# Setup of a fused cross-attention and expert kernel in a new order: load order, key copies on two engines, POOL's order, and TensorE's attention loop in two parts

## The chip, the cores and the metric

The kernel runs on one core of one Trainium2 chip. The metric is the device time of one execution in microseconds, as the median of the runs of a kernel. Engines are called PE (TensorE), DVE (VectorE), ACT (ScalarE), POOL (GpSimd) and SP (SyncE, which only issues DMAs here).

## The reference, cut to what matters

```python
def block(x, ctx, mask):                       # x (2,1024,256), ctx (2,64,256), mask (2,1024,64)
    n = layernorm(x)
    q, k, v = n @ Wq.T + bq, ctx @ Wk.T + bk, ctx @ Wv.T + bv     # 16 heads of 16
    s = where(mask == 0, -1e9, q_h @ k_h.T / sqrt(16))            # per head
    x = x + (concat_h(softmax(s) @ v_h) @ Wo.T + bo)
    f = layernorm(x)
    a = f @ P_w.T
    C1, C2, C3 = (top3_softmax(a @ U.T) for U in (U1, U2, U3))    # 12 experts, 3 chosen
    h = gelu(sum_e C1[:, e] * (f @ W1[e].T))
    return x + sum_e C2[:, e] * (h @ W2[e].T) + C3 @ b2
```

Everything is float32. All twelve experts are multiplied densely, in products that are split into a high and a low part.

## The kernel before, in words

The 2 x 1024 rows are 16 tiles of 128 rows (`T` = 16, `TPB` = 8 for each batch). The program is written by hand for each engine, with semaphores; nothing reorders it. Each engine does its own list in order, so what stands ahead of an instruction on its engine holds it as much as its own waits do.

The work falls into three stages. **Setup** (the first 35 us or so) loads the weights, projects the context to keys and values, and builds the operands that all tiles use. **Attention** goes through the tiles in a software pipeline: in one pass `attention(t)` PE computes the scores of tile t+1, transposes the probabilities of tile t, makes the queries of tile t+2, weighs the values of tile t and projects the output of tile t-1; then `transpose_x(t + 3)`. DVE takes maxima, subtracts, normalises (`normalise1`, L602) and makes low parts (`q_low`, L625); ACT copies, makes high parts and exponentials; POOL computes the inverse deviations and adds the output bias, and during the passes POOL and ACT split twelve chunks of expert weights into a high and a low part (`split_weights`, L366 and L534). **Experts** follows: for each tile two layers of expert products on PE (`expert_pairs`, L920), summed by DVE (L815).

What the scores need, and who makes it in setup:

- `kt` (L676, DVE): the projected keys of both batches, bias added and scaled. `kt_h` (L679, DVE) is its high part and `kt_l` (L681, DVE) the low rest.
- `kt_hh` (L503, ACT): four copies of halves of `kt`, so that both groups of heads have their keys in the upper and the lower 64 partitions. Group 0 is taken from the first 64 partitions of `kt`, group 1 from the last 64. They count `kt_hh_set` up to 4.
- `kbd_l` (`place_low_keys`, L200) and `kbd_hh` (`place_high_keys`, L192): the keys of one batch laid out block-diagonally over the heads, 1024 columns, by a multiplication with a 0/1 pattern. For batch 0 POOL places the low keys and DVE the high ones. For batch 1 POOL places both.
- `mask_bias` (`mask_keys`, L208): the mask as an additive term in bfloat16, by DVE for batch 0 and by POOL for batch 1.
- `q_hl` (high by ACT at L461, low by DVE at L625): query halves, packed so that one matmul takes a high and a low part.

PE starts with `keys_project(0)`, once the key weights (`k_in`) and both the context and the bias `bk` (`ctx_in`, two DMAs on ACT's queue) have landed; then come `transpose_x(0)`, `keys_project(1)`, `queries(0)`, `transpose_x(1)`, `values_project(0)` and `scores(0, 0)`. SP issues the loads of x and the weights in one queue, x tile 0 first. After `attention(1)` PE waits for batch 1's keys and mask (`kbd_set` 3, `mask_set` 1) and enters one loop over t = 2 to 12 (L1111), in which the batch `t // TPB` is worked out from the loop's register: the addresses of `kbd_hh`, `kbd_l` and `v_ext` then come from registers.

POOL's list in setup, from `setup_dve` 5 (L375) to L389: the low keys of batch 0; the inverse deviation of tile 2; two output biases; the low keys of batch 1; `attention(3)`; the high keys of batch 1; `wo_l` (L386, the low part of the output weights); `attention(4)`; the mask of batch 1. Here POOL's `attention(t)` is the inverse deviation of tile t (L355 and L357) and the output bias of tile t-1 (L361).

## Time and profile before

| | us |
|---|---|
| median of 3 runs (411.24 to 412.81) | 412.53 |
| the profiled execution, its own time | 412.67 |
| its span, first to last instruction | 410.9 |
| PE busy (share of the span) | 392.6 (96%) |
| DVE busy | 341.1 (83%) |
| ACT busy | 115.8 (28%) |
| POOL busy | 110.9 (27%) |
| mean granted clock of PE | 0.988 |

A time in brackets behind a row is how long the engine had stood idle before that row, with what released it. A row that starts a little ahead of the end of the row before it on the same engine is normal.

### The profile page before, as it was taken

The page shows a single profiled execution, that of the slowest core. Times are in us where ns is not written, and L with a number is a line of the kernel's source. Part 1 is how long each engine was busy: PE and PEld are TensorE (multiplying, and loading weights), DVE is VectorE, ACT ScalarE, POOL GpSimd, SP SyncE. Part 2 cuts the span into 40 slices and gives each one's busy share as a digit, 9 for nine tenths or more (in the row PEclk, how much of TensorE's full clock was granted, in tenths as well). Part 3 has the DMA queues.
Part 4 walks back from the last instruction along what each step waited for, and adds up shares of the span by engine and source line. Part 5 has one row for each costly group of instructions (what it writes and reads, how often), then busy time and mean ns, then how long its engine had stood idle before and what let it go on. Part 6 is the DMA issues. An engine that isn't in the chain of part 4 may idle for free.

```text
span 410.9 us, 7824 instructions
## 1 busy us (share of the span) xinstructions
PE 392.6 (96%) x2132; PEld 333.4 (81%) x2132; DVE 341.1 (83%) x1036; ACT 115.8 (28%) x263; POOL 110.9 (27%) x165
## 2 busy tenths in 40 slices
PE   4699999999989999999999999999999999999996
PEld 4479889898878788888888888888888888888884
DVE  3788898898895889798898978989788898888875
ACT  3467888888921211010101101011010101101000
POOL 5462647466540211202022020211202022020200
PEclk9889999999989999999999999999999999999999
DMA  7900131222000000000000000000000000000000
GB/s 228 331 0 3 52 102 54 99 87 66 2 0 2 1 2 14 13 0 13 0 13 0 13 13 0 13 0 13 13 0 13 0 13 3 10 13 0 14 0 26
DMA packets 8612, 12.71 MB, mean 31 GB/s; under 512 B 1076, under 2 KB 5016, under 8 KB 8472
## 3 DMA queue, kind: packets, MB, share of 16 engines
q1 hardware_dynamic: 8040, 12.44, 9.2%
q10 hardware_dynamic: 560, 0.13, 0.1%
q8 instruction: 5, 0.08, 0.1%
q14 instruction: 7, 0.06, 0.0%
HBM read 10.47 MB, written 2.10 MB: 31 GB/s over the span
## 4 chain that ended last, share of the span: by engine, by line
PE 87%; DVE 4%; issue 3%; ACT 3%; POOL 1%; DMA 1%; ACTq 0%; POOLq 0%; DVEq 0%
PE banks L920 67%; PE banks L997 4%; PE banks L987 3%; PE banks L962 2%; PE banks L972 2%; PE banks L975 2%; PE banks L977 2%; PE banks L1035 1%; DVE q_hl L625 1%; DMA bk_sb<-in_bk_dram 1%; PE banks L1043 1%; PE banks L1025 1%; ACT w_h L534 1%; PE banks L1008 1%; POOL w_l L366 1%
## 5 line engine op out<-in xcount | busy, mean ns | idle before, releaser
L815 DVE SCALAR_TENSOR_TENSOR s_d<-banks,c_cur,s_d 128x256 f32<-128x256 f32 x165 | 72.6, 479 | 25.2 <-PE banks L920 22.2
L920 PE MATMUL banks<-w_h,xf_h 128*128 128x512 f32 x204 | 81.8, 401 | 0.0
L920 PE MATMUL banks<-w_l,xf_h 128*128 128x512 f32 x204 | 80.3, 394 | 0.0
L920 PE MATMUL banks<-w_h,xf_l 128*128 128x512 f32 x204 | 80.2, 393 | 0.0
L406 POOL TENSOR_TENSOR top_e<-euler,top_d 128x9 f32<-128x9 f32 x16 | 28.9, 1806 | 183.2 <-DVE top_d L765 183.2
L920 PE MATMUL banks<-w_h,h_h 128*128 128x512 f32 x180 | 73.0, 406 | 0.0
L920 PE MATMUL banks<-w_l,h_h 128*128 128x512 f32 x180 | 70.5, 392 | 0.0
L920 PE MATMUL banks<-w_h,h_l 128*128 128x512 f32 x180 | 70.1, 390 | 0.0
L815 DVE SCALAR_TENSOR_TENSOR sum<-banks,c_new,sum 128x256 f32<-128x256 f32 x160 | 66.2, 478 | 3.1 <-PE banks L920 3.1
L561 ACT ACTIVATE h_h<-banks 128x256 fp32r<-128x256 f32 x15 | 5.8, 384 | 153.8 <-PE banks L1043 153.8
L920 PEld LDWEIGHTS banks<-w_l,xf_h 128*128 128x128 f32 x204 | 38.7, 190 | 8.4
L920 PEld LDWEIGHTS banks<-w_h,xf_l 128*128 128x128 f32 x204 | 38.8, 190 | 7.4
L920 PEld LDWEIGHTS banks<-w_h,xf_h 128*128 128x128 f32 x204 | 38.7, 190 | 7.5
L920 PEld LDWEIGHTS banks<-w_l,h_h 128*128 128x128 f32 x180 | 33.8, 188 | 7.6
L920 PEld LDWEIGHTS banks<-w_h,h_l 128*128 128x128 f32 x180 | 33.9, 189 | 6.2
L920 PEld LDWEIGHTS banks<-w_h,h_h 128*128 128x128 f32 x180 | 33.9, 188 | 6.0
L366 POOL TENSOR_TENSOR w_l<-stage,w_h 128x1024 f32 (+1 forms) x12 | 28.8, 2397 | 32.6 <-ACT w_h L534 32.6
L997 PE MATMUL banks<-v_ext,prob_t 128*128 (+1 forms) x256 | 30.1, 273 | 0.5 <-ACT prob_t L476 0.5
L997 PEld LDWEIGHTS banks<-v_ext,prob_t 128*128 128x128 f32 x256 | 29.9, 192 | 0.7 <-issue 0.7
L571 ACT ACTIVATE xn_t<-xn 128x256 f32<-128x256 f32 x16 | 6.7, 419 | 77.3 <-DVE xn L820 77.3
L631 DVE TENSOR_REDUCE s_max<-banks 128x16 f32<-128x1024 f32 x16 | 19.6, 1224 | 7.8 <-PE banks L977 7.8
L476 ACT ACTIVATE prob_t<-banks 128x512 f32<-128x512 f32 x32 | 17.4, 594 | 19.0 <-PE banks L987 19.0
(126 smaller groups left out, 624.3 us busy)
## 6 DMA issues: line engine op xcount, KB each, us to landing
stage<-in_w_t_dram SPq DMA_DIRECT2D x12, 512.0 KB, 3.6
out_dram<-x_all SPq DMA_DIRECT2D x16, 128.0 KB, 1.9
x_all<-in_x_dram SPq DMA_DIRECT2D x1, 1024.0 KB, 7.3
x_all<-in_x_dram SPq DMA_DIRECT2D x1, 768.0 KB, 7.9
mask_all<-in_mask_dram SPq DMA_DIRECT2D x2, 256.0 KB, 5.0
x_all<-in_x_dram SPq DMA_DIRECT2D x2, 128.0 KB, 3.8
wk_sb<-in_wk_t_dram SPq DMA_DIRECT2D x1, 256.0 KB, 3.7
wq_sb<-in_wq_t_dram SPq DMA_DIRECT2D x1, 256.0 KB, 4.5
```

The costliest lines, as they stand in the source:

```text
L366: pool.tensor_tensor(w_l[:, n, :, :], stage[:, slot, :, :], w_h[:, n, :, :].bitcast(F32), ALU.subtract).then_inc(w_split, 1)
L406: pool.tensor_tensor(top_e[:, :], euler[:, :], top_d[:, :, :].rearrange("p r k -> p (r k)"), ALU.pow).then_inc(e_ready, 1)
L476: nc.scalar.activation(prob_t[:, j:j + HP // 2, :], ps_pt[:, j:j + HP // 2, :], ACT.Copy).then_inc(pt_copied, 1)
L631: dve.tensor_reduce(s_max[:, :], ps_s, AX_X, ALU.max).then_inc(s_maxed, 1)
L815: dve.scalar_tensor_tensor(out=sums[e % 2][:, :], in0=product, scalar=weights[:, e:e + 1], in1=sums[e % 2][:, :], op0=ALU.mult, op1=ALU.ad ...
L920: ins = pe.matmul(dst, a(c), b(c), start=(i == 0), stop=(i == len(terms) - 1))
L962: ins = pe.matmul(ps_q[:, m, :], wq_sb[:, c, m * P:(m + 1) * P], xn_t[:, c, :], start=(c == 0), stop=(c == C - 1))
L972: pe.matmul(banks[:, c, :].rearrange("p (h k) -> p h k", k=KEYS), ident_b[:, :], mask_bias[:, t, :].unsqueeze(1).to_broadcast([P, HPC, KEY ...
L975: pe.matmul(banks[:, c, group * HPG * KEYS:(group + 1) * HPG * KEYS], q_hl[:, c, group, :], kbd_hh[:, b, c, group, :, :].rearrange("p h k ...
L977: ins = pe.matmul(banks[:, c, :], q_h[:, c, :], kbd_l[:, b, c, :, :].rearrange("p h k -> p (h k)"), start=False, stop=True)
L987: ins = pe.transpose(ps_pt[:, j, :], prob[:, 2 * j:2 * j + 2, :].rearrange("p h k -> p (h k)"), ident[:, :])
L997: ins = pe.matmul(ps_v[:, j * 2 * VW:(j + 1) * 2 * VW], prob_t[:, j, :], v_ext[:, b, j, :], start=True, stop=True)
```

## The change: what it does

1. SP issues the key weights ahead of x tile 0.
2. PE does both key projections ahead of the first transposes of x.
3. Of the four packed key copies `kt_hh`, ACT keeps the two of group 0; DVE makes the two of group 1, right behind `kt_l`.
4. On DVE the mask of batch 0 comes ahead of the high placement.
5. On POOL the two placements of batch 1 move back: `wo_l` comes first, then the low keys, then `attention(4)`, then the high keys and the mask.
6. PE's loop is parted: t = 2 to 6 with batch 0, then the waits for batch 1's keys and mask, then t = 7 written out, then t = 8 to 12 with batch 1. The batch is a constant in each part.

```diff
@@ SP
+            sp.dma_start(wk_sb[:, :, :], rows(wk_t)).then_inc(k_in, 16)
             sp.dma_start(x_all[:, 0:1, :], x_dram[0][:, 0:1, :]).then_inc(x_in[0], 16)
-            sp.dma_start(wk_sb[:, :, :], rows(wk_t)).then_inc(k_in, 16)
             sp.dma_start(wq_sb[:, :, :], rows(wq_t)).then_inc(q_in, 16)
@@ POOL
             add_output_bias(1)
-            place_low_keys(pool, 1, kbd_set)
             attention(3)
-            pool.wait_ge(kt_hh_set, 4)
-            place_high_keys(pool, 1, kbd_set)
             pool.wait_ge(wo_hi, 1)
             pool.tensor_tensor(wo_l[:, :, :], wo_sb[:, :, :], wo_h[:, :, :].bitcast(F32),
                                ALU.subtract).then_inc(wo_lo, 1)
+            place_low_keys(pool, 1, kbd_set)
             attention(4)
+            pool.wait_ge(kt_hh_set, 4)
+            place_high_keys(pool, 1, kbd_set)
             mask_keys(pool, 1, mask_set)
@@ ACT
-            for group in range(2):
-                for half in range(2):
-                    nc.scalar.activation(kt_hh[half * HALF:(half + 1) * HALF, :, group, :].bitcast(F32R),
-                                         kt[group * HALF:(group + 1) * HALF, :, :], ACT.Copy).then_inc(kt_hh_set, 1)
+            for half in range(2):
+                nc.scalar.activation(kt_hh[half * HALF:(half + 1) * HALF, :, 0, :].bitcast(F32R),
+                                     kt[0:HALF, :, :], ACT.Copy).then_inc(kt_hh_set, 1)
@@ DVE
             dve.tensor_tensor(kt_l[:, :, :], kt[:, :, :], kt_h[:, :, :], ALU.subtract).then_inc(setup_dve, 1)
+            for half in range(2):
+                dve.tensor_copy(kt_hh[half * HALF:(half + 1) * HALF, :, 1, :].bitcast(F32R),
+                                kt[HALF:P, :, :]).then_inc(kt_hh_set, 1)
             normalise1(1)
+            mask_keys(dve, 0, setup_dve)
             dve.wait_ge(consts_set, 11)
             dve.wait_ge(kt_hh_set, 4)
             place_high_keys(dve, 0, setup_dve)
-            mask_keys(dve, 0, setup_dve)
             q_low(0)
@@ PE
             keys_project(0)
+            keys_project(1)
             pe.wait_ge(consts_set, 8)
             transpose_x(0)
-            keys_project(1)
@@ PE, attention
             attention(1, 0, 0)
             transpose_x(4)
+            pe.wait_ge(setup_dve, SETUP)
+            with pe.Fori(2, TPB - 1) as t:
+                attention(t, 0, 0)
+                transpose_x(t + 3)
             pe.wait_ge(kbd_set, 3)
             pe.wait_ge(mask_set, 1)
-            pe.wait_ge(setup_dve, SETUP)
-            with pe.Fori(2, T - 3) as t:
-                attention(t, t // TPB, (t + 1) // TPB)
+            attention(TPB - 1, 0, 1)
+            transpose_x(TPB + 2)
+            with pe.Fori(TPB, T - 3) as t:
+                attention(t, 1, 1)
                 transpose_x(t + 3)
```

How the lists of the engines look at three places, before and after. Line numbers behind the edits differ by one to seven between the two.

DVE in setup, from the keys to the first low part of a query (`kt` the keys, `kbd_hh` the placed high keys, `q_hl` the query halves), before:

```order
L676 TENSOR_SCALAR kt<-banks,bk_sb 128x128 x2
L679 CAST kt_h<-kt 128x256
L681 TENSOR_TENSOR kt_l<-kt,kt_h 128x256
L602 TENSOR_SCALAR xn<-x_all,mean_var,rstd 128x256
L192 TENSOR_TENSOR kbd_hh<-kt_hh,head_in 128x1024
L208 TENSOR_SCALAR mask_bias<-mask_all 128x512
L625 TENSOR_TENSOR q_hl<-q,q_hl 64x2x128 x2
```

The same place on DVE after the change:

```order
L675 TENSOR_SCALAR kt<-banks,bk_sb 128x128 x2
L678 CAST kt_h<-kt 128x256
L680 TENSOR_TENSOR kt_l<-kt,kt_h 128x256
L682 CAST kt_hh<-kt 64x2x128 x2
L601 TENSOR_SCALAR xn<-x_all,mean_var,rstd 128x256
L208 TENSOR_SCALAR mask_bias<-mask_all 128x512
L192 TENSOR_TENSOR kbd_hh<-kt_hh,head_in 128x1024
L624 TENSOR_TENSOR q_hl<-q,q_hl 64x2x128 x2
```

Two casts are new between the low keys and the normalisation of tile 1, and the mask and the placement have changed places.

POOL in setup, from the output biases of tiles 0 and 1 to the mask of batch 1 (`kbd_l` and `kbd_hh` the placed keys, `var_eps` and `rstd` an inverse deviation, `x_all` an output bias), before:

```order
L361 TENSOR_TENSOR x_all<-x_all,bo_sb 128x256 x2
L200 TENSOR_TENSOR kbd_l<-kt_l,head_of 128x1024
L355 TENSOR_TENSOR var_eps<-mean_var,eps 128x1
L357 TENSOR_TENSOR rstd<-var_eps,minus_half 128x1
L361 TENSOR_TENSOR x_all<-x_all,bo_sb 128x256
L192 TENSOR_TENSOR kbd_hh<-kt_hh,head_in 128x1024
L386 TENSOR_TENSOR wo_l<-wo_sb,wo_h 128x512
L355 TENSOR_TENSOR var_eps<-mean_var,eps 128x1
L357 TENSOR_TENSOR rstd<-var_eps,minus_half 128x1
L361 TENSOR_TENSOR x_all<-x_all,bo_sb 128x256
L208 TENSOR_SCALAR mask_bias<-mask_all 128x512
```

The same place on POOL after the change:

```order
L361 TENSOR_TENSOR x_all<-x_all,bo_sb 128x256 x2
L355 TENSOR_TENSOR var_eps<-mean_var,eps 128x1
L357 TENSOR_TENSOR rstd<-var_eps,minus_half 128x1
L361 TENSOR_TENSOR x_all<-x_all,bo_sb 128x256
L383 TENSOR_TENSOR wo_l<-wo_sb,wo_h 128x512
L200 TENSOR_TENSOR kbd_l<-kt_l,head_of 128x1024
L355 TENSOR_TENSOR var_eps<-mean_var,eps 128x1
L357 TENSOR_TENSOR rstd<-var_eps,minus_half 128x1
L361 TENSOR_TENSOR x_all<-x_all,bo_sb 128x256
L192 TENSOR_TENSOR kbd_hh<-kt_hh,head_in 128x1024
L208 TENSOR_SCALAR mask_bias<-mask_all 128x512
```

The low placement has moved behind the weights' low part, the high placement from ahead of it to just ahead of the mask.

PE at the head of the attention loop, the scores of the first half of the heads (`kbd_hh` and `kbd_l` the placed keys; ISA and REGISTER_ALU rows work out values and addresses), before:

```order
L1111 UNCONDITIONAL_BRANCH
L1111 ISA
L970 REGISTER_ALU
L972 ISA
L972 MATMUL banks<-mask_bias,ident_b 128x512
L975 ISA
L975 MATMUL banks<-kbd_hh,q_hl 128x256
L975 ISA
L975 MATMUL banks<-kbd_hh,q_hl 128x256
L977 REGISTER_ALU
L977 MATMUL banks<-kbd_l,q_h 128x512
```

The same place on PE after the change:

```order
L1111 UNCONDITIONAL_BRANCH
L1111 ISA
L972 REGISTER_ALU
L974 ISA
L974 MATMUL banks<-mask_bias,ident_b 128x512
L977 MATMUL banks<-kbd_hh,q_hl 128x256 x2
L979 MATMUL banks<-kbd_l,q_h 128x512
```

The rows ahead of the first matmul are the same; those between it and the matmuls with keys are gone, as are those ahead of each matmul with `v_ext` further down the loop.

## Rows read from the trace of the kernel before

**Rows 1.** The page, chain that ended last: shares of the span by engine.

```profile
PE 87%; DVE 4%; issue 3%; ACT 3%; POOL 1%; DMA 1%; ACTq 0%; POOLq 0%; DVEq 0%
```

**Rows 2.** Timeline, all engines, 0 to 7: start, duration, engine, line, operation.

```profile
1.26 0.42 SPq L287 DMA_DIRECT2D wk_sb<-in_wk_t_dram  x1
...
3.83 0.43 DVE L595 BATCH_NORM_STATS2 bn<-x_all 128x6 f32<-128x256 f32 x1 [3.83 <-DMA x_all<-in_x_dram]
...
5.29 1.19 PE L928 MATMUL banks<-ctx_sb,wk_sb 128*128 128x128 f32 x4 [5.29 <-DMA bk_sb<-in_bk_dram]
...
6.76 0.43 DVE L595 BATCH_NORM_STATS2 bn<-x_all 128x6 f32<-128x256 f32 x1 [0.54 <-DMA x_all<-in_x_dram]
```

**Rows 3.** DMA issues: tile, queue, count, KB each, us from issue to landing.

```profile
wk_sb<-in_wk_t_dram SPq DMA_DIRECT2D x1, 256.0 KB, 3.7
```

**Rows 4.** Chain that ended last, in order of time: start, us, what.

```profile
1.30 3.85 DMA bk_sb<-in_bk_dram
...
6.48 0.43 PE banks L953 x2
```

**Rows 5.** Timeline, all engines, 7 to 14.

```profile
7.80 0.61 DVE L676 TENSOR_SCALAR kt<-banks,bk_sb 128x128 f32<-128x128 f32 x2 [0.39 <-PE banks L928]
...
8.44 0.29 DVE L679 CAST kt_h<-kt 128x256 fp32r<-128x256 f32 x1
...
9.11 0.41 DVE L602 TENSOR_SCALAR xn<-x_all,mean_var,rstd 128x256 f32<-128x256 f32 x1
9.28 2.00 POOL L200 TENSOR_TENSOR kbd_l<-kt_l,head_of 128x1024 fp32r<-128x1024 f32 x1 [0.96 <-DVE kt_l L681]
...
10.28 2.08 DVE L192 TENSOR_TENSOR kbd_hh<-kt_hh,head_in 128x1024 fp32r<-128x1024 f32 x1 [0.76 <-ACT kt_hh L503]
...
10.86 0.85 ACT L461 ACTIVATE q_hl<-q 64x256 fp32r<-64x256 f32 x2
...
12.72 0.85 DVE L625 TENSOR_TENSOR q_hl<-q,q_hl 64x256 fp32r<-64x256 f32 x2
...
13.83 0.58 PE L972 MATMUL banks<-mask_bias,ident_b 128*128 128x512 bf16 x1 [2.87 <-DVE q_hl L625]
```

**Rows 6.** Timeline, all engines, 16 to 26.

```profile
16.49 1.90 POOL L200 TENSOR_TENSOR kbd_l<-kt_l,head_of 128x1024 fp32r<-128x1024 f32 x1
...
17.87 0.67 DVE L602 TENSOR_SCALAR xn<-x_all,mean_var,rstd 128x256 f32<-128x256 f32 x1
...
18.46 1.21 DVE L637 TENSOR_TENSOR s_d<-banks,s_max 128x1024 f32<-128x1024 f32 x1
...
24.64 1.26 POOL L386 TENSOR_TENSOR wo_l<-wo_sb,wo_h 128x512 fp32r<-128x512 f32 x1
24.69 1.37 DVE L602 TENSOR_SCALAR xn<-x_all,mean_var,rstd 128x256 f32<-128x256 f32 x1
```

**Rows 7.** Timeline, 26 to 35, around the entry of PE's attention loop.

```profile
26.99 0.61 PE L972 MATMUL banks<-mask_bias,ident_b 128*128 128x512 bf16 x1 [0.45 <-DVE q_hl L625]
...
30.16 1.94 POOL L208 TENSOR_SCALAR mask_bias<-mask_all 128x512 bf16<-128x512 int32 x1
...
32.60 0.40 DVE L602 TENSOR_SCALAR xn<-x_all,mean_var,rstd 128x256 f32<-128x256 f32 x1
...
33.64 0.85 DVE L625 TENSOR_TENSOR q_hl<-q,q_hl 64x256 fp32r<-64x256 f32 x2 [0.64 <-ACT q_hl L461]
...
34.74 0.39 PE L972 MATMUL banks<-mask_bias,ident_b 128*128 x1
```

**Rows 8.** Stretches, PE alone: length, busy (instructions), granted clock, DMA share, GB/s.

```profile
13.83:16.61 2.78, 2.78 (x10) 0.50 1.00 396
20.62:22.02 1.40, 1.40 (x9) 1.00 0.00 0
41.16:42.60 1.44, 1.44 (x9) 1.00 0.00 0
26.99:30.79 3.80, 3.80 (x17) 0.57 0.00 0
```

## The prediction, made before the changed kernel had run

> **What bounds the kernel now.** I read the page's chain of waits first. It gives TensorE 87% of the span, DVE 4% and a DMA 1% [rows 1]: after setup the kernel is TensorE's, so a setup that ends earlier or later moves the end by about as much. Every edit lies in the first 35 us or in the attention loop, so I read the start next, all engines in order of time. The reader should see three things there.
>
> First, what TensorE waits for. Its first matmul at 5.29 is released by the small `bk` load, issued at 1.30 on ACT's queue and landed at 5.15; the key weights, issued at 1.26, land 3.7 us later at 4.96 [rows 2 to 4]. x tile 0, first on SP's queue, has DVE running at 3.83.
>
> Second, the path from the keys to the first scores. DVE starts `kt` at 7.80 and ends the low part of query 0 at 13.57; TensorE starts `scores(0)` at 13.83 after 2.87 us idle [rows 5]. In between POOL places the low keys (9.28, 2.00 us, to 11.28) and DVE places the high keys (10.28, 2.08 us, to 12.36). The same 1024 columns take DVE 1.21 us when one operand is a PSUM bank [rows 6]. So DVE's placement, released by ACT's key copies at 10.28, did little until POOL's ended: 12.36 is 1.08 after 11.28. **What holds the first scores is the access that DVE and POOL share, not ACT's copies.**
>
> Third, DVE's 0.41 us normalisation shows the same. At 17.87 it takes 0.67 and ends 0.15 after POOL's low-key placement; at 24.69 it takes 1.37 and ends 0.16 after POOL's `wo_l`; at 9.11, begun ahead of POOL's operation, it takes 0.41 [rows 5, 6].
>
> The sum below is against the profiled execution: 412.67 us, its span of 410.9 and 1.8 around it. It stands 0.14 over the median of 412.53.
>
> **Key weights first on SP's queue.** TensorE gains nothing at its start, since `bk` still lands at about 5.15. Both key projections now run ahead of the transposes, which had taken 0.43 us between them [rows 4], so the keys can be ready 0.43 earlier. The price is x tile 0: behind the weights it lands when they did, 1.16 later (4.96 against about 3.80). DVE does statistics, normalisation and statistics of tile 1 before `kt`, in order, with 0.54 and 0.39 us idle in that stretch [rows 2, 5]: 0.93 absorbed, 0.23 left. So `kt` starts between 0.43 earlier (tile not late) and 0.23 later. I take +0.2, since the weights' own landing is the nearest row. The Trainium skill's page DMA: Bandwidth & Descriptors, section Bandwidth, gives a fabric ceiling of 435 GB/s, by which the 256 KB of weights ahead of the tile would cost an estimated 0.60 us, the slack would cover it and this term would be near -0.36. The rows show 226 GB/s for that stretch (256 KB in 1.16 us), so I stay with them.
>
> **Two key copies from ACT to DVE, mask ahead of the placement.** Taken from ACT, the two copies free nothing that waits: DVE's placement was held to 11.28 anyway. ACT's high parts of query 0 ended at 11.71 [rows 5]; a tile 1.16 later brings them to 12.9 at most, and DVE asks for them at 13.4 by the count below. Put on DVE, each is a cast like `kt_h`'s, 0.29 us, and the first stands right behind `kt_l`, where the normalisation at 9.11 stood, 0.17 ahead of POOL's 2.00 us placement [rows 5]. So the first gets in ahead of POOL, as the normalisation did. The second and the normalisation of tile 1 then stand behind POOL, and behind them the mask and the high placement. From POOL's end to the low part of query 0 there were 1.44 us (11.28 to 12.72). Now there are the second copy's rest 0.15, the normalisation 0.33, the mask 0.34 and a placement of 1.2: 2.0 us. **+0.56.** Bounds: 0 if both copies and the normalisation get in ahead of POOL, +1.1 if nothing of two copies (0.58), the normalisation (0.41), the mask (0.34) and the placement (1.2) hides beside POOL. Another order changes little: POOL's 2.00 and DVE's work need the access one after the other. The mask runs near 11.9, where before it ran from 12.36, so its own load is asked for hardly earlier.
>
> **POOL's order.** The second low placement leaves 16.49 to 18.39, so the normalisation at 17.87 is free: 0.41 in place of 0.67, **-0.26** (bounds -0.26 and 0), on the path through the scores' subtraction. POOL then runs `wo_l` (1.26) and that low placement (1.90) where it ran the high placement, of the same 1024 columns, and `wo_l` [rows 6]. The two together end at the same time, so the normalisation at 24.69 waits until about 26.06 again: **0** (bounds -0.96, if it slips between the two, and +0.05). Last, the high placement comes after attention(4) and pushes POOL's mask of batch 1 from 30.16 to 32.05, its end from 32.10 to 34.0. The normalisation of tile 4, free at 32.60 before, ends 0.15 after that, 34.15. DVE's low part of query 3 had started at 33.64, when ACT was ready; it starts near 34.15: **+0.5** for `scores(3)`, which began at 34.74 [rows 7] (bounds 0 and +0.6). `wo_l` comes 1.9 us earlier, and nothing waited for it.
>
> **TensorE's loop parted.** It removes no wait: the last operation of batch 1's setup ended at 32.10, the loop began at 34.74. What it can save is address work: with fixed batch the loop drops the instructions ahead of each key and value matmul. Scores with their first part to the probabilities' transposes take 1.44 us in the loop, 1.40 written out [rows 8]. Over eleven passes that is 0.44 at most; the loop's path goes through POOL's and DVE's work in between, so I take part of it and a little for the pass that now stands written out: **-0.3** (bounds -0.9, twice that, and 0). The entry of a second loop is priced at nothing: the first was entered at 34.74, 0.25 after query 3's low part, a gap like that ahead of `scores(0)` (13.57 to 13.83).
>
> Sum: 0.2 + 0.56 - 0.26 + 0 + 0.5 - 0.3 = +0.70, so 413.4 on the profiled execution and, less 0.14, **413.2 us**.
>
> **Rivals.**
> - *The setup does what its order suggests.* The tile is not late (-0.43) and the copies get in ahead of POOL (0): -0.43 - 0.26 + 0.5 - 0.3 = -0.49, or 412.0 on the median. For it: DVE's idle 0.93, and the normalisation that did get in at 9.11. Against: 1.16 us for the weights' landing, and POOL's start only 0.17 behind DVE's.
> - *TensorE keeps its clock.* `scores(0)` ran at a granted clock of 0.50, the 1.2 GHz level, after 2.87 us idle, and took 2.78 us; the same scores at 1.00, the 2.4 GHz level, took 1.40 to the next work [rows 8]. The transposes and value products of the first tile now stand later in that idle stretch and break it up. If the clock holds, it gives back 1.38: about 411.8. Against: those are 1.5 us of work in over 4 us. The Trainium skill's page TensorE: Matmul & The Clock Gate, Part 1, says that the gate's watch does not start over with a kernel, by which the low stretches would fall differently from one execution to the next; one profiled execution cannot show that.
> - *Slower: a further low stretch.* The 0.5 us that the mask of batch 1 adds leaves TensorE idle right at the loop's entry, behind value products. At 26.99 TensorE came from a pause of 0.45 [rows 7], and the granted clock of the 3.80 us behind it is 0.57, for the most part the lower level [rows 8]. If it falls here too, `scores(3)` costs 1.38 more, and the 3.80 at half the rate 1.9 at most; I take 1.5: 413.2 + 1.5 = 414.7. It decides if the granted clock from 35 to 38.5 reads 0.50. Against: in the loop `scores` ran at 1.00 [rows 8].
>
> **How the numbers follow.** The forecast has 0.60 (its own range 412.3 to 413.9), the first rival 0.20, the clock kept 0.10, the further low stretch 0.10. A measurement of this kernel can tell about 0.5% from no change, 2.06 us: below 410.5 or above 414.6. Below needs the first two rivals together and a little more: 0.04. Above is most of the third: 0.08. The rest, 0.88, is no change. The range takes in both faster cases with 0.4 below them, and above it stops just short of the slower one, whose 0.10 is what it leaves out with the ends of the others: 411.4 to 414.6.
>
> **What would show it.** Right: TensorE's first matmul still near 5.3; DVE's first statistics near 4.9 and `kt` near 8.0; one DVE copy of the keys, or the normalisation behind it, stretched to end 0.15 after POOL's low placement; `scores(0)` near 14.5; the normalisation of tile 2 at 0.41, that of tile 3 still above 1.2, that of tile 4 stretched to POOL's mask. Wrong: `scores(0)` at or before 13.8; tile 4's normalisation at 0.41; or a difference that arises in the loop's passes, in place of the first 36 us.

## The result, and the profile after

The changed kernel takes **410.41 us** (median of 22 runs, 408.56 to 412.40). Timed beside it on the same chip, the kernel before takes 411.34 (22 runs, 409.89 to 412.88). The ratio is **0.9968 [0.9953, 0.9984]**: faster by 0.32%. That is less than the 0.5% named in the prediction, but with this many runs the interval tells it from no change. The forecast of 413.2 was wrong. 410.41 lies under its range, and the difference has the other sign: -0.93 us where +0.70 was worked out. The ratio on record is not the quotient of the two medians (that would be 0.9977). The times lie in steps, as shown below, and a median of such times can jump from one step to the next, so verdicts here go by the ratio and its interval.

The profiled execution of the change takes 409.95 us with a span of 408.2, so 2.7 less than the span of 410.9 before. How much of that comes from the edits, and how much from the execution that the profiler happened to catch, is the question of the experiments.

The chain of waits gives TensorE a smaller share than before [rows 1]:

```profile
PE 82%; DVE 5%; issue 5%; ACT 4%; POOL 2%; DMA 1%; ACTq 0%; POOLq 0%; DVEq 0%; SPq 0%
```

The start, on the timeline of all engines from 0 to 7 (start, duration, engine, line, operation), with the landing of the key weights as the view of DMA issues has it (the last column is us from issue to landing):

```profile
0.80 0.44 SPq L286 DMA_DIRECT2D wk_sb<-in_wk_t_dram  x1
...
1.33 0.48 ACTq L439 DMA_DIRECT2D bk_sb<-in_bk_dram  x1
...
4.46 0.43 DVE L594 BATCH_NORM_STATS2 bn<-x_all 128x6 f32<-128x256 f32 x1 [4.46 <-DMA x_all<-in_x_dram]
...
4.76 2.04 PE L930 MATMUL banks<-ctx_sb,wk_sb 128*128 128x128 f32 x8 [4.76 <-DMA bk_sb<-in_bk_dram]
```

```profile
wk_sb<-in_wk_t_dram SPq DMA_DIRECT2D x1, 256.0 KB, 3.1
```

The weights land 3.1 us behind their issue instead of 3.7 [rows 3], and `bk`, issued at 1.33, has TensorE going at 4.76 instead of 5.29 [rows 2, 4]. x tile 0 has DVE going at 4.46, 0.63 later than before.

From the keys to the first scores, all engines, 7 to 14:

```profile
7.33 0.58 DVE L675 TENSOR_SCALAR kt<-banks,bk_sb 128x128 f32<-128x128 f32 x2
...
8.73 2.20 DVE L682 CAST kt_hh<-kt 64x256 fp32r<-64x256 f32 x2
8.78 2.00 POOL L200 TENSOR_TENSOR kbd_l<-kt_l,head_of 128x1024 fp32r<-128x1024 f32 x1 [0.46 <-DVE kt_l L680]
...
10.96 0.41 DVE L601 TENSOR_SCALAR xn<-x_all,mean_var,rstd 128x256 f32<-128x256 f32 x1
11.29 0.42 DVE L208 TENSOR_SCALAR mask_bias<-mask_all 128x512 bf16<-128x512 int32 x1
...
11.43 0.69 PE L955 MATMUL banks<-ident,xn 128*128 128x128 f32 x2 [1.48 <-DVE xn L601]
...
11.62 1.22 DVE L192 TENSOR_TENSOR kbd_hh<-kt_hh,head_in 128x1024 fp32r<-128x1024 f32 x1
...
11.91 1.91 PE L938 MATMUL banks<-wv_sb,ctx_dup 128*128 128x256 f32 x4
...
12.87 0.85 DVE L624 TENSOR_TENSOR q_hl<-q,q_hl 64x256 fp32r<-64x256 f32 x2
...
13.98 0.58 PE L974 MATMUL banks<-mask_bias,ident_b 128*128 128x512 bf16 x1 [0.16 <-issue]
```

These rows answer [rows 5]. `kt`, the keys, starts 0.47 earlier. The two key copies on DVE take 2.20 us together, and the second ends 0.15 after POOL's low placement (10.93 and 10.78). So the normalisation of tile 1 moves from 9.11 to 10.96, TensorE waits 1.48 us for it, and its value products now end at 13.8, just ahead of the scores: the 2.87 us of idle time in front of `scores(0)` are gone.

DVE from 15 to 25, the first maximum and the normalisations of tiles 2 and 3 [rows 6]; then POOL, DVE and TensorE at the loop's entry, 29 to 33 [rows 7]:

```profile
15.93 1.23 DVE L630 TENSOR_REDUCE s_max<-banks 128x16 f32<-128x1024 f32 x1 [1.00 <-PE banks L979]
17.19 0.41 DVE L601 TENSOR_SCALAR xn<-x_all,mean_var,rstd 128x256 f32<-128x256 f32 x1
...
23.73 1.41 DVE L601 TENSOR_SCALAR xn<-x_all,mean_var,rstd 128x256 f32<-128x256 f32 x1
```

```profile
29.13 1.89 POOL L192 TENSOR_TENSOR kbd_hh<-kt_hh,head_in 128x1024 fp32r<-128x1024 f32 x1
...
30.62 0.54 DVE L601 TENSOR_SCALAR xn<-x_all,mean_var,rstd 128x256 f32<-128x256 f32 x1
31.11 1.94 POOL L208 TENSOR_SCALAR mask_bias<-mask_all 128x512 bf16<-128x512 int32 x1
...
31.20 1.22 DVE L624 TENSOR_TENSOR q_hl<-q,q_hl 64x256 fp32r<-64x256 f32 x2
...
32.68 0.39 PE L974 MATMUL banks<-mask_bias,ident_b 128*128 x1 [0.33 <-DVE q_hl L624]
```

The normalisation of tile 2 is free (0.41), that of tile 3 isn't (1.41). That of tile 4 starts under POOL's high placement and ends 0.14 after it, beside the start of POOL's mask (31.11); the mask then stretches DVE's low part of query 3 from 0.85 to 1.22 us.

TensorE's stretches (length, busy time with instructions, granted clock) [rows 8]:

```profile
13.98:15.93 1.95, 1.95 (x10) 1.00 0.97 387
26.08:27.50 1.42, 1.42 (x9) 1.00 0.00 0
102.83:122.47 19.64, 17.47 (x118) 0.91 0.00 1
```

From `scores(0)` to the first maximum it takes 1.95 us instead of 2.78. `scores(2)`, which ran in a stretch of 0.57 before, runs at the upper level, 2.4 GHz. A stretch at the lower level is left behind 117, at the end of attention, as there was one before.

```profile
7.55 1.97 PE L962 MATMUL banks<-xn_t,wq_sb 128*128 128x128 f32 x8
...
9.93 1.03 PE L936 MATMUL banks<-wv_sb,ctx_dup 128*128 128x256 f32 x4
```

```profile
13.98 0.58 PE L974 MATMUL banks<-mask_bias,ident_b 128*128 128x512 bf16 x1 [0.16 <-issue]
...
15.04 0.39 PE L974 MATMUL banks<-mask_bias,ident_b 128*128 128x512 bf16 x1
```

The four value products take 1.03 us behind the rise at 9.80, and 1.91 in the change, where they run ahead of the rise. In the change's `scores(0)` the same mask product takes 0.58 us ahead of 14.82 and 0.39 behind it. So the two kernels differ in this way: before, the clock rose at 9.80, fell at 13.21, just ahead of `scores(0)`, rose at 16.62, and fell again from 26.86 to 30.28. In the change it rose once, in the middle of `scores(0)`, and stayed up until 117.22.

The places where TensorE starts the scores of a tile cut the two profiled executions into pieces that add up (differences of start times on the timeline; the last piece is from the values of tile 15 to the end; the 0.26 us from the low part to `scores(0)`, the same in both, is left out):

| piece, us | before | after | difference |
|---|---|---|---|
| start to `kt` | 7.80 | 7.33 | -0.47 |
| `kt` to the end of query 0's low part | 5.77 | 6.39 | +0.62 |
| `scores(0)` to the first maximum | 2.78 | 1.95 | -0.83 |
| first maximum to `scores(1)` | 4.01 | 3.75 | -0.26 |
| `scores(1)` to `scores(2)` | 6.37 | 6.40 | +0.03 |
| `scores(2)` to `scores(3)` | 7.75 | 6.60 | -1.15 |
| `scores(3)` to `scores(14)`, the loop | 70.53 | 70.15 | -0.38 |
| `scores(14)` to the values of tile 15 | 19.91 | 19.64 | -0.27 |
| from there to the end | 285.7 | 285.7 | 0 |

The expert stage is the same to 0.1 us. And **the runs lie in steps of the mean granted clock**, which counts the recorded low stretches alone. Of the 22 runs of the change five have 0.990 (median 412.0), twelve 0.995 or 0.996 (410.4) and five 1.00 (408.8). Of 35 runs of the kernel before, 17 have 0.985 to 0.988 (median 412.6) and 18 have 0.992 to 0.994 (411.2); six of the 17 lie at 411.4 to 411.7, so the mean alone doesn't set the time. The execution that the prediction was worked out on, 412.67 at 0.988, is one of the former.

### The profile page after: what moved, and what is told of

Same layout as the page of the kernel before. It is cut to its first block, busy times and chain, and to the rows that moved or that the text cites. A ratio compares the mean times of both kernels' runs of the same rounds, so it can differ in the third digit from the quotient of the medians.

```text
span 408.2 us, 7663 instructions
## 1 busy us (share of the span) xinstructions
PE 390.8 (96%) x2132; PEld 331.8 (81%) x2132; DVE 342.4 (84%) x1038; ACT 115.1 (28%) x261; POOL 111.1 (27%) x165
## 4 chain that ended last, share of the span: by engine, by line
PE 82%; DVE 5%; issue 5%; ACT 4%; POOL 2%; DMA 1%; ACTq 0%; POOLq 0%; DVEq 0%; SPq 0%
PE banks L922 66%; PE banks L989 2%; PE banks L964 2%; PE banks L999 2%; PE banks L974 2%; PE banks L1037 1%; DVE q_hl L624 1%; PE banks L977 1%; PE banks L979 1%; ACT w_h L533 1%; POOL w_l L366 1%; ACT prob L468 1%; PE banks L1045 1%; PE banks L1027 1%; DMA x_all<-in_x_dram 1%
## 5 line engine op out<-in xcount | busy, mean ns | idle before, releaser
L922 PE MATMUL banks<-w_h,h_l 128*128 128x512 f32 x180 | 70.1, 389 | 0.0
L999 PE MATMUL banks<-v_ext,prob_t 128*128 128x34 f32 x256 | 30.1, 273 | 0.2 <-ACT prob_t L476 0.2
```

The lines of the kernel that those rows point to most:

```text
L922: ins = pe.matmul(dst, a(c), b(c), start=(i == 0), stop=(i == len(terms) - 1))
L999: ins = pe.matmul(ps_v[:, j * 2 * VW:(j + 1) * 2 * VW], prob_t[:, j, :], v_ext[:, b, j, :], start=True, stop=True)
```

## The experiments

All were timed in five rounds beside the kernel before. Two theories stood against each other at first. *Order*: the time follows from when operands are ready, so the parts add up. *Clock*: what the change gained is that TensorE runs less at 1.2 GHz, because its idle stretches fall elsewhere.

### One part at a time

Edit: each part alone on the kernel before. `e1_loads` is the load order and the key projections together, `e2_copies` the copies and the mask, `e3_pool` POOL's order, `e4_loop` the parted loop.

```diff
@@ e1_loads (SP, PE)
+            sp.dma_start(wk_sb[:, :, :], rows(wk_t)).then_inc(k_in, 16)
             sp.dma_start(x_all[:, 0:1, :], x_dram[0][:, 0:1, :]).then_inc(x_in[0], 16)
-            sp.dma_start(wk_sb[:, :, :], rows(wk_t)).then_inc(k_in, 16)
...
             keys_project(0)
+            keys_project(1)
             pe.wait_ge(consts_set, 8)
             transpose_x(0)
-            keys_project(1)
@@ e2_copies (ACT, DVE)
-            for group in range(2):
-                for half in range(2):
+            for half in range(2):
...
+                dve.tensor_copy(kt_hh[half * HALF:(half + 1) * HALF, :, 1, :].bitcast(F32R),
+                                kt[HALF:P, :, :]).then_inc(kt_hh_set, 1)
             normalise1(1)
+            mask_keys(dve, 0, setup_dve)
...
-            mask_keys(dve, 0, setup_dve)
@@ e3_pool (POOL)
-            place_low_keys(pool, 1, kbd_set)
             attention(3)
-            pool.wait_ge(kt_hh_set, 4)
-            place_high_keys(pool, 1, kbd_set)
...
+            place_low_keys(pool, 1, kbd_set)
             attention(4)
+            pool.wait_ge(kt_hh_set, 4)
+            place_high_keys(pool, 1, kbd_set)
@@ e4_loop (PE)
-            with pe.Fori(2, T - 3) as t:
+            with pe.Fori(2, TPB - 1) as t:
...
+            attention(TPB - 1, 0, 1)
+            transpose_x(TPB + 2)
+            with pe.Fori(TPB, T - 3) as t:
```

> The kernel before, with only the load order changed (key weights ahead of x tile 0) and both key projections ahead of the first transposes. Theory A (sizes read from the two traces, the rest is where the lower clock level falls): bk lands near 4.65 in place of 5.15, x tile 0 near 4.45 in place of 3.80, kt starts near 7.33 in place of 7.80, and scores(0) starts 0.45 earlier, near 13.4; the time falls by about 0.5, to 0.9988. Theory B (the load order is what made the change faster): the time falls by 0.9 or more, to 0.9978 or lower. Theory C (the forecast: the tile is as late as the weights were): kt starts near 8.0 and the time rises by 0.2.

> The kernel before, with only the two key copies of group 1 moved from ACT to DVE and the mask ahead of the placement on DVE. Theory A: the second copy ends 0.15 after POOL's low placement, scores(0) starts 0.6 later than before, near 14.4, and the time rises by about 0.6, to 1.0015. Theory B (the copies are what helped): scores(0) starts earlier than 13.8 and the time falls.

> The kernel before, with only POOL's order changed. Theory A: the normalisation of tile 2 takes 0.41 (-0.26), that of tile 3 still ends 0.15 after POOL's second operation (0), and the low part of query 3 or the normalisation of tile 4 is held by the mask of batch 1 or the placement ahead of it (+0.4): the time moves by +0.1, to 1.0003, unless a stretch at the lower clock level goes. Theory C (the forecast): +0.24.

> The kernel before, with only TensorE's loop parted by batch. Theory A: nothing changes ahead of 34.7; from the first scores of the loop to the scores written out behind it 70.15 us in place of 70.53, so the time falls by 0.4, to 0.9990. Theory B' (the loop is where the whole gain comes from): -0.9, to 0.9978.

| | us (runs) | ratio to before |
|---|---|---|
| e1_loads | 412.05 (12) | 0.9996 [0.9980, 1.0012] |
| e2_copies | 412.88 (12) | 1.0027 [1.0009, 1.0045] |
| e3_pool | 412.51 (12) | 1.0012 [0.9993, 1.0030] |
| e4_loop | 411.13 (12) | 0.9983 [0.9966, 1.0000] |

The copies alone are slower, the loop alone perhaps faster, the other two make no difference. Added up they give +0.18%, and the whole gives -0.32%: the parts don't add up, by 0.50%, about 0.4% either way (an estimate from the five intervals). In `e1_loads` the keys are earlier (7.53) and `scores(0)` runs at the upper level (1.57 us to the maximum). POOL, DVE and TensorE in that kernel, 14 to 21, show why nothing comes of it:

```profile
16.19 1.90 POOL L200 TENSOR_TENSOR kbd_l<-kt_l,head_of 128x1024 fp32r<-128x1024 f32 x1
16.37 1.87 DVE L602 TENSOR_SCALAR xn<-x_all,mean_var,rstd 128x256 f32<-128x256 f32 x1
...
20.32 0.61 PE L972 MATMUL banks<-mask_bias,ident_b 128*128 128x512 bf16 x1 [1.58 <-DVE q_hl L625]
```

The maximum is done early enough that tile 2's normalisation starts just behind POOL's low placement of batch 1 and takes 1.87 us; TensorE then waits 1.58 us, and its next scores run at the lower level.

### Undoing the copies, and keeping TensorE busy in setup

`e5_actcopies` is the change with all four key copies on ACT again. In `e6_before_filler` (the kernel before) and `e7_after_filler` (the change) TensorE gets seven matmuls whose results nobody reads; `e8_best` is `e5_actcopies` with the matmuls of `e7_after_filler`. The added wait for `s_ready` is one that `scores(2)` has anyway; it puts two of the matmuls close to them.

```diff
@@ e5_actcopies, against the change (ACT, DVE)
-            for half in range(2):
+            for group in range(2):
+                for half in range(2):
...
-                dve.tensor_copy(kt_hh[half * HALF:(half + 1) * HALF, :, 1, :].bitcast(F32R),
-                                kt[HALF:P, :, :]).then_inc(kt_hh_set, 1)
@@ e6_before_filler, against the kernel before (PE)
+            def filler(n):
+                for _ in range(n):
+                    pe.matmul(banks[:, 1, 0:D], ident[:, :], wq_sb[:, 0, :], start=True, stop=True)
...
             values_project(0)
+            filler(5)
...
+            pe.wait_ge(s_ready, 2)
+            filler(1)
             transpose_x(3)
+            filler(1)
@@ e7_after_filler, against the change (PE), with the last three lines above
             queries(0)
+            filler(3)
             transpose_x(1)
             values_project(0)
+            filler(2)
```

> The changed kernel with one part undone: ACT makes all four packed key copies again, everything else stays as changed. Order theory (what counts is when the operands of the first scores are ready): DVE loses two casts and the blocked placement, the first low part ends 0.6 us earlier (scores(0) at about 13.4 instead of 13.98), and the time falls by 0.6 us against the changed kernel, to about 409.8. Clock theory (what counts is the level of TensorE's clock in the first scores): tile 1's normalisation goes back to about 8.9, the value products are done by 11, TensorE is idle again for some 2.3 us ahead of scores(0) and runs them at the lower level; from scores(0) to the first maximum it takes about 2.8 instead of 1.95 us, so that the maximum comes no earlier than 15.9, and the time is 0 to 1 us above the changed kernel's: 410.4 to 411.4.

> The kernel before, with seven more matmuls on TensorE whose results nobody reads (128 x 256 float32, into a bank that is free then): five behind the value products of setup, where TensorE was idle for 2.87 us ahead of scores(0), and one on each side of the transposes of x tile 3 ahead of scores(2). No data gets ready earlier. Clock theory: scores(0) and scores(2) run at the upper level; scores(0) to the first maximum falls from 2.78 to about 1.9 to 2.0 us, scores(2) to its maximum from 2.81 to about 1.75; the time falls by 1 to 2 us, to 409.3 to 410.3, at or under that of the changed kernel. Order theory: added work on TensorE can only cost, 0 to +0.4 us, so 411.3 to 411.7.

> The changed kernel with the same seven unused matmuls: three behind the first queries (where TensorE waits 1.48 us for tile 1), two behind the value products, one on each side of the transposes of x tile 3. Clock theory: the value products fall from 1.91 to about 1.0 us and scores(0) to the first maximum stays at 1.9; little is left to gain, the time is 0 to 0.8 us under the changed kernel's, 409.6 to 410.4, and the gap to the kernel before with the same matmuls shrinks to under 0.6 us. Order theory: 0 to +0.4 us on the changed kernel, 410.4 to 410.8, and the gap between the two with the added matmuls stays at 0.9 us as without.

> The changed kernel with ACT making all four packed copies and with the seven unused matmuls. Clock theory: scores(0) at about 13.4 and at the upper level, first maximum at about 15.3; 0.6 us under the changed kernel with the added matmuls, 409.0 to 409.8. Order theory: 0.6 us under the changed kernel for the copies, 0 to +0.4 for the matmuls: 409.8 to 410.2.

| | us (runs) | ratio to before |
|---|---|---|
| e5_actcopies | 410.10 (12) | 0.9967 [0.9949, 0.9985] |
| e6_before_filler | 411.68 (12) | 1.0012 [0.9993, 1.0031] |
| e7_after_filler | 410.16 (12) | 0.9952 [0.9929, 0.9975] |
| e8_best | 410.83 (12) | 0.9968 [0.9943, 0.9992] |

The clock theory missed `e5_actcopies`: TensorE waits 1.64 us ahead of `scores(0)`, and yet runs them at the upper level, 1.58 us to the maximum. The record of the clock shows what was different: here the level first rises at 12.80, inside that wait, and the value products ahead of it take 1.91 us. In the kernel before, the level had risen at 9.80 and was down again at 13.21. From `kt` to query 0's low part it is 5.74 us, as the order theory said, against 6.39 in the change; but `kt` starts at 7.93 in this execution, so `scores(0)` comes at 13.93 and little is left in the median. `e6_before_filler` did at `scores(0)` what the clock theory said (1.58 us) and gained nothing: tile 2's normalisation again took 1.88 us beside POOL's placement, `scores(1)` came at 20.63 (20.62 before), and the lower level came there. **On the kernel before, TensorE's speed in `scores(0)` is worth nothing, since POOL's placement ends when it ends.** The profile of `e15_before_tail` below, whose setup is that of the kernel before, says the same: there the level doesn't fall after its rise at 8.59, `scores(0)` takes 1.58 us, and `scores(1)` comes at 20.55. `e7_after_filler` came out in the clock theory's range, 409.6 to 410.4, but that theory had its gap to `e6_before_filler` under 0.6, and it is 1.52. `e8_best`, at 410.83, missed both theories (409.0 to 409.8 and 409.8 to 410.2). It has five runs at 1.00 with a median of 408.1, but seven others at 410.7 to 411.8.

### Parts in pairs, and the change without one of them

`e9_loads_pool` is the kernel before with the edits of `e1_loads` and `e3_pool`, `e11_filler_pool` with those of `e6_before_filler` and `e3_pool`. The other three are the change with one part taken back:

```diff
@@ e10_no_pool (POOL)
+            place_low_keys(pool, 1, kbd_set)
             attention(3)
+            pool.wait_ge(kt_hh_set, 4)
+            place_high_keys(pool, 1, kbd_set)
...
-            place_low_keys(pool, 1, kbd_set)
             attention(4)
-            pool.wait_ge(kt_hh_set, 4)
-            place_high_keys(pool, 1, kbd_set)
@@ e12_no_loads (SP, PE)
-            sp.dma_start(wk_sb[:, :, :], rows(wk_t)).then_inc(k_in, 16)
             sp.dma_start(x_all[:, 0:1, :], x_dram[0][:, 0:1, :]).then_inc(x_in[0], 16)
+            sp.dma_start(wk_sb[:, :, :], rows(wk_t)).then_inc(k_in, 16)
...
-            keys_project(1)
             pe.wait_ge(consts_set, 8)
             transpose_x(0)
+            keys_project(1)
@@ e13_no_loop (PE)
-            pe.wait_ge(setup_dve, SETUP)
-            with pe.Fori(2, TPB - 1) as t:
...
             pe.wait_ge(kbd_set, 3)
             pe.wait_ge(mask_set, 1)
...
+            with pe.Fori(2, T - 3) as t:
+                attention(t, t // TPB, (t + 1) // TPB)
```

> The kernel before with two parts of the change: the loads' and the key projections' order, and POOL's order. Interplay theory: the loads' order alone gained nothing because scores(0) at full clock brings tile 2's normalisation forward to 16.4, under POOL's low placement of batch 1 (16.2 to 18.1), where it took 1.87 us; TensorE then waited 1.58 us and ran scores(1) and (2) at the lower level. With POOL's new order that normalisation takes 0.41, scores(1) starts at about 19.2 instead of 20.32, and the time is that of the whole change, 410.0 to 410.6. Additive theory: the sum of the two alone, -0.04% and +0.12%, so 411.4 to 411.9.

> The changed kernel with POOL's order as before. Interplay theory: the first maximum ends at about 17, tile 2's normalisation falls under POOL's low placement of batch 1 again (0.7 to 1.9 us instead of 0.41), scores(1) is later by 0.3 to 1.5 and TensorE's lower level comes back there; 411.3 to 412.3. Additive theory: POOL's order alone cost 0.12%, so without it 409.7 to 410.2.

> The kernel before with the seven unused matmuls (five behind the value products, one on each side of the transposes of x tile 3) and with POOL's order of the change. Interplay theory: the matmuls alone kept scores(0) at the upper level but ran tile 2's normalisation into POOL's placement (1.88 us), and the lower level came at scores(1) instead; with POOL's order it takes 0.41, scores(1) starts at about 19.2 and at the upper level, and the time is 409.3 to 410.4, no worse than that of the whole change without any of its loads, copies or loop. Additive theory: the two alone were +0.12% each, so 411.9 to 412.4.

> The changed kernel with the loads and the key projections ordered as before (copies, mask, POOL and loop stay changed). If the loads' order carries the gain: the keys come 0.5 us later, scores(0) at about 14.4 and, as with the copies alone, behind a wait and at the lower level, scores(0) to the first maximum 2.2 to 2.8 us; 411.5 to 412.5. If POOL's order and the loop carry it together: 410.4 to 410.9.

> The changed kernel with the attention loop in one piece, as before. By the two traces the loop's part is 0.38 us of 70.5. If the gain is made in setup: 0.3 to 0.4 us over the changed kernel, 410.7 to 410.9 (ratio to before about 0.9977), tile 3's scores still near 32.7. If the parts only work together, so that the loop is needed as POOL's and the loads' orders were: 411.2 to 411.6.

| | us (runs) | ratio to before | tile 2's normalisation, us | `scores(2)` to `scores(3)`, us |
|---|---|---|---|---|
| e9_loads_pool | 411.10 (12) | 0.9997 [0.9978, 1.0016] | 0.41 | 7.57 |
| e10_no_pool | 411.47 (12) | 0.9993 [0.9975, 1.0011] | 1.36 | 6.38 |
| e11_filler_pool | 410.93 (12) | 0.9990 [0.9973, 1.0007] | 0.41 | 7.57 |
| e12_no_loads | 411.16 (12) | 0.9995 [0.9978, 1.0012] | 0.41 | 6.59 |
| e13_no_loop | 411.96 (12) | 1.0007 [0.9990, 1.0025] | 0.41 | 7.57 |

The interplay theory said that the loads' order (or filled setup) gains nothing alone, since it only brings tile 2's normalisation under POOL's placement, and that with POOL's order it gives the gain of the whole change. `e10_no_pool` came out as it said. The two pairs did not (it had 410.0 to 410.6 for the first and 409.3 to 410.4 for the second): tile 2's normalisation is 0.41 and `scores(1)` earlier (20.05 and 19.12), but the gain is lost again by `scores(3)`, where they and `e13_no_loop` show the same 7.57 us, all three at the upper level, against 6.60 in the change. These three have POOL's new order and the loop in one piece. (`e3_pool` has both too; there `scores(2)` ran at the lower level, and TensorE's own work reached past the wait.) POOL and TensorE in `e13_no_loop`, 31 to 35:

```profile
31.62 1.94 POOL L208 TENSOR_SCALAR mask_bias<-mask_all 128x512 bf16<-128x512 int32 x1
...
32.48 0.38 PE L955 MATMUL banks<-ident,xn 128*128 128x128 f32 x2
...
34.17 0.39 PE L974 MATMUL banks<-mask_bias,ident_b 128*128 x1 [1.31 <-issue]
```

TensorE is done at 32.86 and query 3's low part at 32.94, but the first scores of the loop start at 34.17, 0.61 after POOL's mask of batch 1 ends at 33.56; in `e9_loads_pool` and `e11_filler_pool` it is 0.61 and 0.62 after theirs. In one piece, the loop waits for batch 1's mask before it enters. Parted, it waits five passes later, and `scores(3)` starts at 32.68 while the mask still runs to 33.05. **So POOL's order and the parted loop belong together: the first moves the mask back, and the second takes away the wait for it, 0.97 us (7.57 against 6.60).** The row says "issue" there: the profile names no releaser, and the mask is inferred from the three equal distances and from the loop that doesn't have the wait.

`e12_no_loads` fell between its two expectations (410.4 to 410.9 and 411.5 to 412.5), and `e13_no_loop` above both of its own (410.7 to 410.9 and 411.2 to 411.6). Taken out of the change one at a time, the loads' order, POOL's order and the parted loop each leave no gain that is clear of noise (0.9995, 0.9993, 1.0007; the first two intervals still overlap that of the whole change), while without DVE's copies the gain stays (`e5_actcopies`, 0.9967).

### The same question at a place that the change doesn't touch

TensorE idles for 1.57 us at the end of attention, and the first expert products behind that run at the lower level. Three unused matmuls fill the gap; they give no data earlier. `e14_after_tail` has them on the change, `e15_before_tail` on the kernel before, `e16_both` on `e7_after_filler`, `e17_act_tail` on `e5_actcopies` and `e18_act_all` on `e8_best`.

```diff
             logits(0)
             weigh_values(T - 2, BATCH - 1)
+            for _ in range(3):
+                pe.matmul(banks[:, 3, 0:D], ident[:, :], wq_sb[:, 0, :], start=True, stop=True)
             output_project(T - 3)
```

> The changed kernel with three unused matmuls (128 x 256 float32, a free bank) where TensorE waits 1.57 us at the end of attention, ahead of tile 13's output projection at 115.87. Clock theory: the first expert products no longer fall to the lower level (117.5 to 120.5); from the scores of tile 14 at 102.83 to the values of tile 15 at 122.47, 19.64 us become 18.3, and the median falls by 0.8 to 1.3, to 409.1 to 409.6. Rival, that the lower level has another cause and only goes along with the wait: no change, 410.2 to 410.6, the stretch still there.

> The kernel before with the same three unused matmuls at the end of attention. Clock theory: 19.91 us from the scores of tile 14 to the values of tile 15 become 18.3; the median falls by 1.0 to 1.6, to 409.7 to 410.3, as far as the whole change brought it. Rival: no change, 411.2 to 411.5.

> The changed kernel with the seven unused matmuls in setup and the three at the end of attention. Clock theory: most runs keep the upper level throughout, 408.0 to 408.8, faster than every other version. Rival: as the seven alone, 410.1.

> The changed kernel with ACT making all four key copies and three unused matmuls in TensorE's wait at the end of attention. If DVE's copies cost their 0.6 us in setup and the tail's stretch 1.3 to 1.6: 0.3 to 0.6 under the changed kernel with the tail filled (408.93), so 408.3 to 408.6. If the copies' place is worth nothing in the median, as it was without the filled tail (410.10 against 410.41): 408.6 to 409.0.

> The same with the seven unused matmuls in setup as well. If a lower level in setup still costs something: most runs at a granted clock of 1.00 and a median of 407.9 to 408.3, the fastest of all. If setup's lower level no longer decides: within 0.2 us of the version without them, or over it where the added matmuls delay the first scores, as in the version with ten on the changed kernel (scores(0) at 15.25): 408.4 to 409.0.

| | us (runs) | ratio to before | `scores(14)` to tile 15's values, us |
|---|---|---|---|
| e14_after_tail | 408.93 (6) | 0.9936 [0.9915, 0.9958] | 18.03 |
| e15_before_tail | 409.70 (6) | 0.9951 [0.9933, 0.9969] | 18.31 |
| e16_both | 409.04 (6) | 0.9934 [0.9916, 0.9952] | 18.00 |
| e17_act_tail | 409.05 (8) | 0.9944 [0.9920, 0.9968] | 18.31 |
| e18_act_all | **408.28** (6) | **0.9926 [0.9907, 0.9945]** | 18.33 |

TensorE at the end of attention, first the change and then the kernel before with the three matmuls (L1125; they show as six instructions):

```profile
115.87 0.38 PE L922 MATMUL banks<-wo_h,a_h 128*128 128x256 f32 x1 [1.57 <-DVE a_l L654]
...
118.36 0.63 PE L922 MATMUL banks<-w_l,xf_h 128*128 128x512 f32 x1
118.79 0.63 PE L922 MATMUL banks<-w_h,xf_h 128*128 128x512 f32 x1
```

```profile
115.18 1.54 PE L1125 MATMUL banks<-wq_sb,ident 128*128 128x256 f32 x6
116.91 0.39 PE L920 MATMUL banks<-wo_h,a_h 128*128 128x256 f32 x1 [0.19 <-DVE a_l L655]
...
118.41 0.40 PE L920 MATMUL banks<-w_h,xf_h 128*128 128x512 f32 x1
118.65 0.39 PE L920 MATMUL banks<-w_h,xf_l 128*128 128x512 f32 x1
```

With the gap filled the same product takes 0.39 us, not 0.63; the piece falls from 19.91 to 18.31 in the kernel before and from 19.64 to 18.03 in the change, and the medians by 1.59 (411.29 to 409.70) and 1.48 (410.41 to 408.93). **Three useless matmuls take the kernel before about as far as the whole change takes it: 409.70 against 410.41, with intervals that overlap.** The rival, no change, is out, and the cause is shown here: the matmuls bring no data earlier. Unfilled, the wait is followed by a low stretch often but not always: in the profiles of `e5_actcopies` and `e8_best` the same wait, 1.55 and 1.56 us, is followed by none, and the piece takes 18.33 and 18.32 us. None of the five profiles with the gap filled has one.

The piece still differs by 0.28 between the two kernels with no low stretch in either (18.31 and 18.03). That is TensorE's last wait in it, ahead of tile 15's values: 0.48 us in the kernel before and 0.18 in the change. It goes with the key copies: it is 0.18 in the eight kernels in which DVE makes two of them (the change, `e2_copies`, `e7_after_filler`, `e10_no_pool`, `e12_no_loads`, `e13_no_loop`, `e14_after_tail`, `e16_both`) and 0.48 in the twelve in which ACT makes all four. Why an edit in setup does this 110 us later, no run shows.

`e18_act_all` beats both kernels. All its six runs are at 1.00. `e17_act_tail`, the same without the setup matmuls, has three of eight at 0.999 or 1.00 and is 0.77 slower in the median, with intervals that overlap; in its profile a low stretch from 24.84 makes `scores(2)` to `scores(3)` 7.62 us, where `e18_act_all` has 6.59. So a lower level in setup still costs something once the order lets the gain through. `e16_both`, 409.04 where the clock theory had 408.0 to 408.8, shows the price of filling too much: `scores(0)` starts at 15.25, held by the added matmuls.

## Why the prediction was wrong, step by step

- **The baseline.** The sum was set against one execution, 412.67 at a granted clock of 0.988, and "less 0.14" took it to the median of three. Over 22 runs that median is 411.34, 1.2 lower. The low stretch at 26.99 in that execution [rows 8] was taken as part of the kernel. With the tail filled, the kernel before ran the same code there at the upper level: `scores(2)` to `scores(3)` took 6.38 us against 7.75, so this one stretch is 1.37 us of the -2.7 between the profiles.
- **Key weights first (+0.2) had the wrong sign.** The input that failed is x tile 0: it was taken to land where the weights did, 1.16 later. It was 0.63 late, and the 0.93 of idle time covered it, so the term came out near the prediction's other bound, the -0.43 of a tile that isn't late. A second input failed and cost nothing: `bk` did not land at 5.15 as before. With TensorE starting at 5.29 its eight key matmuls (2.04) would have ended at 7.33 and `kt` have started 0.04 behind them, as before; they started at 4.76 and ended at 6.80, and `kt` waited for DVE's own list alone (no idle time stands at its row). The term made -0.47 here, and it scatters: the twelve kernels with this order (the change among them) start `kt` at 7.23 to 8.12, the eight with the old one (the kernel before among them) at 7.73 to 8.10. The medians are 7.52 and 7.78, so the term is about -0.3. The estimate of 0.60 from the Trainium skill's page DMA: Bandwidth & Descriptors, section Bandwidth, which the prediction set aside for the rows, lies near the 0.63, and by it the term would have been -0.36; but the tile was also issued 0.50 later (1.30 against 0.80), so the 0.63 doesn't show how long the weights' transfer held it.
- **Copies on DVE (+0.56) held: +0.62**, by the mechanism named: one copy gets in, the second ends 0.15 after POOL's placement. `e2_copies` (6.42 from `kt`) and `e5_actcopies` (5.74) confirm it from both sides. What the step missed is that the same delay of tile 1's normalisation moves TensorE's value products up against `scores(0)`, and the 0.30 us that the copies' move takes off the end of attention.
- **POOL's order: tile 2 (-0.26) and tile 3 (0) held**, at -0.26 and +0.03. But -0.26 was worked out for a maximum at its old time. Where the maximum comes earlier, the placement of batch 1 would have held the normalisation for up to 1.88 us, and its removal is what lets an earlier maximum through (`e1_loads`, `e6_before_filler`, `e10_no_pool`). Tile 4 (+0.5) had the mechanism wrong. The step had the normalisation start under POOL's mask and wait for its end. In the change it was ready earlier and ended beside the mask's start. `e14_after_tail` has the very case of the step, 1.35 us ahead of the mask's end, and there the normalisation takes 0.41:

```profile
31.70 1.94 POOL L208 TENSOR_SCALAR mask_bias<-mask_all 128x512 bf16<-128x512 int32 x1
...
32.29 0.41 DVE L601 TENSOR_SCALAR xn<-x_all,mean_var,rstd 128x256 f32<-128x256 f32 x1
```

Against the 6.38 us of `scores(2)` to `scores(3)` at the upper level in the kernel before, the change's 6.60 makes the term +0.22; query 3's low part, 1.22 us beside the mask in place of 0.85, is the row that shows a delay.
- **The loop (-0.3) held in size, -0.38**, and `e4_loop` alone shows the same (70.17 against 70.53). "It removes no wait" was wrong: with POOL's mask moved back, the loop in one piece would have waited for it, 0.97 us. The prediction asked what waits there before, not what would wait there beside the other edits.
- **The clock was left out of the sum.** Its level was taken as unchanged, and a rival had the rest. Without it the terms come to -0.47 + 0.62 - 0.26 + 0.03 + 0.22 - 0.38 - 0.27 = -0.51, the last for the end of attention, which the sum did not have. In the profiles the clock adds -0.83 in `scores(0)` and -1.37 in `scores(2)`, which makes -2.71, the difference of the pieces. In the medians it adds about -0.4 to the -0.51 (an estimate: -0.93 less that sum), and by the ratio, 0.32% or 1.3 us, about -0.8. The rival "TensorE keeps its clock", given 0.10, was the nearest at 411.8, but not by its mechanism: no clock was kept through the idle stretch. TensorE ran the value products and the first half of `scores(0)` at the lower level, and the gain is that the upper level came during `scores(0)`, at 14.82, and did not go again in setup. Of the 2.8 us from the forecast to the median, the baseline makes 1.2, the terms 1.2 (+0.70 against -0.51) and the clock about 0.4, by the same estimate.
- The rule cited there, from the Trainium skill's page TensorE: Matmul & The Clock Gate, Part 1, that the gate's watch does not start over with a kernel, fits what the runs show: the same kernel runs at 0.990, 0.996 or 1.00. `e14_after_tail` has the change's setup instruction for instruction, and its profile shows 2.67 us from `scores(0)` to the maximum and 7.72 from `scores(2)` to `scores(3)`, where the change's own profile shows 1.95 and 6.60. Its clock first rises at 16.25, the change's at 14.82, with the same code ahead of it. So a stretch in setup is a matter of odds. The order goes along with them: over the twenty profiles, one of each kernel, the first rise lies at 8.59 to 11.27 in the eight kernels with the old load order and at 11.00 to 17.11 in the twelve with the new one. Which of the edits shifts the odds by how much stays open.
- The slower rival, a further low stretch at the loop's entry, did not happen in the change; `e9_loads_pool`, whose profile has one there (0.50 from 35 to 37, and a loop of 72.22 us where others take 70.1 to 70.6), shows that it could have.

## What to carry to other kernels

Before a sum of tenths is set against a profile, look at the granted clock of many runs: a time that goes in steps of over 1 us says that the profile is one draw, and low stretches in it are not part of the kernel. Where the record of the clock has not begun, read the durations of a repeated product. An idle stretch of the busiest engine can cost more than its length, and filling it with useless work can be worth as much as a new order. Price an edit beside the other edits: an operand that is earlier is worth nothing until the next thing it waits for is out of the way, and an operation that is moved back must be followed to every wait that collects it, at a loop's entry above all.

## What was not expected of the hardware

- Every one of the twenty profiled executions starts at the lower level's pace, and the first rise comes late: at 8.59 to 17.11 us. The first eight query matmuls take 1.97 us in the kernel before and 2.05 in the change, those of tile 1 in the change, behind the rise, 1.05. In `e9_loads_pool`, with the rise at 17.11, all of `scores(0)` ran at the lower level, 2.78 us to the maximum, with no fall ahead of it.
- Between two operations that POOL runs back to back (31.02 to 31.11) DVE's waiting normalisation (30.62, 0.54 us) got in, though the next of POOL's was ready.
- POOL's mask (integer in, bfloat16 out, 1.94 us) held DVE's two-operand low part by only 0.37 us in the change. The normalisation of tile 4 ran beside it in 0.41 us in `e14_after_tail` and `e17_act_tail`, begun 1.35 and 1.36 ahead of its end. Begun within 0.2 of the mask's start, it took 0.58 and 0.69 (`e3_pool`, `e5_actcopies`); in five others it began 0.51 to 0.57 ahead of the mask's end and ended 0.14 to 0.15 after it. POOL's placements held the normalisation until they ended wherever it began under one (1.87 us in `e1_loads`). What in the mask holds DVE near its start and its end, and not between, stays open.
